# Routed experts' blocks with the loop cut at another place and four row buffers

## What was changed

The order of steps for a block becomes `turn_x b+1`, `fetch b+2`, `down b-1`, `turn b`, `up b+1`, with `up 0` in the lead. There are four row buffers instead of two, with a semaphore each; a fetch of block b waits until DVE has made h of block b-3 (its semaphore counts to b-2), where it waited until the row numbers of block b-2 had been copied. Register loads are made by `expert_of`: in a turn of the loop, one ahead of the first `down`, one behind each `down`, and one behind the first `up`. What is cut at the end joins two semaphores of the first set-up into one and changes nothing in the loop.

```diff
--- before.py
+++ after.py
@@ -353,6 +353,7 @@
 
 SLOTS = 80
 RESULTS = 4
+ROWS = 4
 KINDS = 3
 ROW = D + 1
 ZERO_FILLS = 10
@@ -362,8 +363,8 @@
 class Steps:
 
 
-    def __init__(self, count, tile, lead, trail, each=2):
-        self.count, self.tile, self.lead, self.trail, self.each = count, tile, lead, trail, each
+    def __init__(self, count, tile, lead, trail, each=2, cycle=2):
+        self.count, self.tile, self.lead, self.trail, self.each, self.cycle = count, tile, lead, trail, each, cycle
         self.turns = (count - 4) // each
         assert self.turns * each == count - 4
 
@@ -375,13 +376,13 @@
     def pair(self, it):
         yield "turn_begins", None, None
         for j in range(self.each):
-            yield from self.tile(self.each * it + 2 + j, j % 2, False, False)
+            yield from self.tile(self.each * it + 2 + j, (2 + j) % self.cycle, False, False)
 
     def rest(self):
         yield "turn_begins", None, None
-        yield from self.tile(self.count - 2, 0, False, False)
-        yield from self.tile(self.count - 1, 1, False, True)
-        yield from ((what, self.count - 1, 1) for what in self.trail)
+        for t in (self.count - 2, self.count - 1):
+            yield from self.tile(t, t % self.cycle, False, t == self.count - 1)
+        yield from ((what, self.count - 1, (self.count - 1) % self.cycle) for what in self.trail)
 
 
 def router_tile(t, par, first, last):
@@ -405,14 +406,15 @@
         yield "down", t - 1, 1 - par
 
 
-def block_tile(b, par, first, last):
-    yield "up", b, par
+def block_tile(b, row, first, last):
     if not last:
-        yield "turn_x", b + 1, 1 - par
-        yield "fetch", b + 2, par
+        yield "turn_x", b + 1, (row + 1) % ROWS
+        yield "fetch", b + 2, (row + 2) % ROWS
     if not first:
-        yield "down", b - 1, 1 - par
-    yield "turn", b, par
+        yield "down", b - 1, (row - 1) % ROWS
+    yield "turn", b, row
+    if not last:
+        yield "up", b + 1, (row + 1) % ROWS
 
 
 class SparseMoe:
@@ -433,7 +435,7 @@
         self.shared_chunks = -(-2 * inter // P)
         self.router = Steps(TILES, router_tile, ("norm", "turn_x"), ())
         self.shared = Steps(TILES, shared_tile, ("norm", "turn_x", "scatter"), ("turn", "down"))
-        self.blocks = Steps(SLOTS, block_tile, ("fetch0", "fetch1", "turn_x"), ("down",), 4)
+        self.blocks = Steps(SLOTS, block_tile, ("fetch0", "fetch1", "turn_x", "up"), ("down",), 4, ROWS)
 
         self.zeroed = k.sem("moe0_zeroed")
         self.var_ready = k.sem("moe0_var_ready")
@@ -463,11 +465,10 @@
         self.dve_step = k.sem("moe0_dve_step")
 
         self.scattered = [k.sem(f"moe0_scattered{i}") for i in range(2)]
-        self.fetched = [k.sem(f"moe0_fetched{i}") for i in range(2)]
+        self.fetched = [k.sem(f"moe0_fetched{i}") for i in range(ROWS)]
         self.kept = [k.sem(f"moe0_kept{i}") for i in range(RESULTS)]
         self.stored = [k.sem(f"moe0_stored{i}") for i in range(2)]
         self.carried = k.sem("moe0_carried")
-        self.ids_read = k.sem("moe0_ids_read")
 
     def buffers(self, sb):
         inter = self.inter
@@ -495,7 +496,7 @@
         self.silu = sb("moe0_silu", [P, 2, inter])
         self.h = sb("moe0_h", [P, 2, 2 * inter])
         self.hT = sb("moe0_hT", [P, 2, self.shared_chunks, P])
-        self.rows = sb("moe0_rows", [P, 2, ROW])
+        self.rows = sb("moe0_rows", [P, ROWS, ROW])
         self.home = sb("moe0_home", [P, RESULTS], U32)
         self.result = sb("moe0_result", [P, RESULTS, D])
         self.y = sb("moe0_y", [P, 2, D])
@@ -587,29 +588,26 @@
 
 
 
-    experts = [None]
-
-    def load_expert(b):
-        experts.append(pe.value_load(m.table[0:1, bass.ds(b, 1)], min_val=0, max_val=E - 1))
-
-    done = [0]
-
-    def block(what, b, par):
+    experts, place = {}, [0]
+
+    def expert_of(b, ahead):
+        at = b if isinstance(b, int) else place[0] + ahead
+        if at not in experts:
+            experts[at] = pe.value_load(m.table[0:1, bass.ds(b, 1)], min_val=0, max_val=E - 1)
+        return experts[at]
+
+    def block(what, b, row):
+        par = row % 2 if row is not None else None
         if what == "turn_begins":
             experts.clear()
-            done[0] = 0
+            place[0] = 0
         if what == "turn_x":
-            pe.wait_ge(m.fetched[par], (b - par) * 8 + 16)
+            pe.wait_ge(m.fetched[row], (b - row) * (16 // ROWS) + 16)
             if begun(b - 1):
                 pe.wait_ge(m.xT_ready, 2 * TILES + b - 1)
-            turn(k.bank[:, par, :], m.rows[:, par, :], m.xT_full)
+            turn(k.bank[:, par, :], m.rows[:, row, :], m.xT_full)
         if what == "up":
-            if not experts:
-                load_expert(b - 1)
-            if done[0] == 0:
-                load_expert(b)
-            done[0] += 1
-            expert = experts[done[0]]
+            expert = expert_of(b, 1)
             pe.wait_ge(m.xT_ready, 2 * TILES + b + 1)
             if begun(b - 1):
                 pe.wait_ge(m.bh_ready, b - 1)
@@ -617,8 +615,9 @@
                 last = nc.tensor.matmul(k.bank[:, 2 + par, 0:2 * inter], m.xT[:, par, c, :],
                                         cols(m.w_up[:, c, :], expert, 2 * inter), start=(c == 0), stop=(c == KD - 1))
             last.then_inc(m.bup_full, 1)
-            if done[0] < (2 if isinstance(b, int) else m.blocks.each):
-                load_expert(b + 1)
+            if begun(b):
+                expert_of(b - 1, 0)
+            place[0] += 1
         if what == "turn":
             pe.wait_ge(m.bh_ready, b + 1)
             if begun(b - 1):
@@ -628,7 +627,7 @@
                                            m.h[:, par, c * m.half:(c + 1) * m.half], k.ident[:])
             last.then_inc(m.hT_full, 1)
         if what == "down":
-            expert = experts[done[0] if isinstance(b, int) and b == SLOTS - 1 else done[0] - 1]
+            expert = expert_of(b, -1)
             pe.wait_ge(m.hT_ready, TILES + b + 1)
             if begun(b - 1):
                 pe.wait_ge(m.by_ready, b - 1)
@@ -638,6 +637,8 @@
                                         w_down[0:m.half, bass.ds(expert * 2 * D + c * D, D)],
                                         start=(c == 0), stop=(c == 1))
             last.then_inc(m.y_full, 1)
+            if not isinstance(b, int) or b + 2 < SLOTS:
+                expert_of(b + 2, 1)
 
     go_through(m.blocks, pe, block)
 
@@ -825,7 +828,7 @@
                             ALU.mult).then_inc(m.bh_ready, 1)
             if begun(b - RESULTS + 1):
                 dve.wait_ge(m.kept[r], (b - r) * 4)
-            v.tensor_copy(m.home[:, r:r + 1], m.rows[:, par, D:ROW].bitcast(U32)).then_inc(m.ids_read, 1)
+            v.tensor_copy(m.home[:, r:r + 1], m.rows[:, row, D:ROW].bitcast(U32))
         if what == "down":
             dve.wait_ge(m.y_full, TILES + b + 1)
 
@@ -886,14 +889,15 @@
         sp.wait_ge(m.scattered[par], 16 * TILES)
     sorted_in = m.sorted_in.rearrange("(s p) d -> s p d", p=P)
 
-    def block(what, b, par):
+    def block(what, b, row):
         if what in ("fetch0", "fetch1"):
             i = int(what[5])
             sp.dma_start(m.rows[:, i, :], sorted_in[i]).then_inc(m.fetched[i], 16)
         if what == "fetch" and not (isinstance(b, int) and b >= SLOTS):
 
-            sp.wait_ge(m.ids_read, b - 1)
-            sp.dma_start(m.rows[:, par, :], sorted_in[bass.ds(b, 1)].rearrange("o p d -> p (o d)")).then_inc(m.fetched[par], 16)
+            if begun(b - ROWS + 2):
+                sp.wait_ge(m.bh_ready, b - ROWS + 2)
+            sp.dma_start(m.rows[:, row, :], sorted_in[bass.ds(b, 1)].rearrange("o p d -> p (o d)")).then_inc(m.fetched[row], 16)
 
     go_through(m.blocks, sp, block)
...
```

More of the change, by code:

```diff
@@ L926, in __init__ @@
         self.tables = k.sem("attn_tables")
-        self.tables_step = k.sem("attn_tables_step")
         self.var_ready = k.sem("attn_var_ready")
@@ L1381, in attention_pool @@
     g.memset(m.mask_q[:], 0.0)
-    g.memset(m.mask_k[:], 0.0).then_inc(m.tables_step, 1)
-    pool.wait_ge(m.tables_step, 1)
+    g.memset(m.mask_k[:], 0.0).then_inc(k.table_step, 1)
+    pool.wait_ge(k.table_step, 2)
     g.affine_select(out=m.mask_q[:], in_=m.mask_q[:], compare_op=ALU.is_ge, fill=MASKED, base=0,
@@ L2214, in program @@
         consts = k.consts = sem("consts")
-        consts_step = sem("consts_step")
+        k.table_step = sem("table_step")
         k.stored = sem("stored")
@@ L2285, in _ @@
         def _(pool):
-            nc.gpsimd.memset(k.ident[:], 0.0).then_inc(consts_step, 1)
+            nc.gpsimd.memset(k.ident[:], 0.0).then_inc(k.table_step, 1)
             nc.gpsimd.memset(k.minus_half[:], -0.5).then_inc(consts, 1)
-            pool.wait_ge(consts_step, 1)
+            pool.wait_ge(k.table_step, 1)
             nc.gpsimd.affine_select(out=k.ident[:], in_=k.ident[:], compare_op=ALU.not_equal, fill=1.0, base=0,
```

## The computation

```python
scores = softmax(t @ gate_w.T)                    # t: 4096 x 256
weights, indices = top_k(scores, 2)               # 16 experts
for e in range(16):
    w_e = sum(where(indices == e, weights, 0.0))
    y = y + ((silu(t @ w1[e].T) * (t @ w3[e].T)) @ w2[e].T) * w_e[:, None]    # inner size 176
z = swiglu(t, sw1, sw3, sw2)                      # the shared expert
```

## Baseline

| | |
|---|---|
| time, median of 3 runs | 2264.89 us (2263.42 to 2267.68) |
| the profiled execution's own time | 2262.32 us |
| its span in the trace | 2260.5 us |
| PE busy | 2044.2 us, 90% of the span |
| DVE, ACT, POOL busy | 58%, 33%, 14% |
| chain of work that ended last | PE 77%, DVE 9%, issue 6%, DMA 4% |
| L617 (`up` of the blocks), PE MATMUL x320 | 114.5 us busy, 25.9 us idle before |
| L637 (`down` of the blocks), PE MATMUL x320 | 89.3 us busy, 0.6 us idle before |
| `moe_rows<-sorted_in` transfers | 80 of 128.5 KB |

### Profiler output for the unedited kernel

One profiled execution on the slowest core, in us unless ns is written; L12 is line 12 of the kernel. 1 busy time (PEld: TensorE's weight loads), 2 busy tenths in 40 slices (PEclk: granted clock), 3 DMA queues, 4 the chain that ended last, 5 costly groups with the idle time before them and its releaser, 6 DMA issues.

```text
span 2260.5 us, 34928 instructions
## 1 busy us (share of the span) xinstructions
PE 2044.2 (90%) x10162; PEld 1455.7 (64%) x10211; DVE 1316.9 (58%) x3916; ACT 740.8 (33%) x1495; POOL 306.3 (14%) x459
## 2 busy tenths in 40 slices
PE   7999999997689888885579999999999999999998
PEld 3544454443667655553367887778777787777887
DVE  3565655553533222223667777777777777777653
ACT  1233323332234322322433443334333343333321
POOL 1000000001055333333000010011100011000000
PEclk7899989988599999998779999999999999999999
DMA  9800000000022222223111101111011110111100
GB/s 347 159 1 0 0 0 0 0 0 1 0 81 93 76 77 77 74 77 143 66 52 52 57 6 56 56 52 56 5 56 56 52 45 16 56 56 38 43 20 32
DMA packets 75462, 120.74 MB, mean 53 GB/s; under 512 B 18420, under 2 KB 59508, under 8 KB 74868
## 3 DMA queue, kind: packets, MB, share of 16 engines
q1 hardware_dynamic: 68468, 100.93, 14.1%
q0 software_dynamic: 6912, 18.92, 2.3%
HBM read 81.73 MB, written 38.08 MB: 53 GB/s over the span
## 4 chain that ended last, share of the span: by engine, by line
PE 77%; DVE 9%; issue 6%; DMA 4%; ACT 3%; POOL 1%; SPq 0%; DVEq 0%; POOLq 0%; ACTq 0%
PE bank L184 20%; PE bank L193 10%; PE bank L1146 5%; PE bank L1175 5%; DMA moe_rows<-sorted_in 3%; PE bank L561 3%; PE bank L1185 3%; PE bank L617 2%; PE bank L1624 2%; PE bank L1108 2%; DVE conv L1845 2%; PE bank L579 2%; PE bank L637 2%; PE bank L524 2%; PE bank L1212 2%
## 5 line engine op out<-in xcount | busy, mean ns | idle before, releaser
L184 PE MATMUL bank<-moe_xT,up_w 128*128 128x256 f32 x2304 | 552.3, 383 | 0.0
L184 PEld LDWEIGHTS bank<-moe_xT,up_w 128*128 128x128 f32 x2304 | 433.9, 190 | 69.7 <-issue 11.4
L193 PE MATMUL bank<-down_w,moe_hT 128*128 128x256 f32 x1152 | 306.5, 389 | 34.0 <-ACT moe_y L230 18.4
L227 ACT ACTIVATE moe_silu<-bank 128x256 f32<-128x256 f32 x288 | 110.7, 384 | 636.2 <-PE bank L184 636.2
L193 PEld LDWEIGHTS bank<-down_w,moe_hT 128*128 128x128 f32 x1152 | 203.9, 190 | 74.2 <-issue 28.8
L1325 DVE TENSOR_REDUCE q_slots<-bank 128x4 f32<-128x1024 f32 (+1 forms) x96 | 116.3, 1221 | 124.9 <-PE bank L1146 124.9
L1251 ACT ACTIVATE probs<-bank 128x1024 f32<-128x1024 f32 x96 | 98.4, 1025 | 201.8 <-PE bank L1175 201.8
L617 PE MATMUL bank<-up_w,moe_xT 128*128 x320 | 114.5, 481 | 25.9 <-issue 25.3
L1146 PE MATMUL bank<-kT,qT 16*128 16x256 f32 (+1 forms) x1024 | 124.9, 376 | 0.0
L1866 DVE TENSOR_TENSOR_SCAN m<-bank,delta 128x256 f32<-128x256 f32 x128 | 86.6, 676 | 61.8 <-PE bank L1663 60.5
L824 DVE TENSOR_TENSOR moe_h<-moe_silu,bank 128x176 f32<-128x176 f32 x80 | 27.0, 337 | 152.6 <-ACT moe_silu L696 149.9
(11 more groups left out here) (293 smaller groups left out, 3226.9 us busy)
## 6 DMA issues: line engine op xcount, KB each, us to landing
up_w<-comb_rows SPq DMA_DIRECT2D x32, 768.0 KB, 5.2
comb_got<-results SPq DMA_DIRECT2D x16, 768.0 KB, 7.8
moe_rows<-sorted_in SPq DMA_DIRECT2D x80, 128.5 KB
sorted_in<-zero SPq DMA_DIRECT2D x10, 1024.0 KB, 10.3
down_w<-comb_rows SPq DMA_DIRECT2D x16, 512.0 KB, 7.6
up_w<-in_up SPq DMA_DIRECT2D x2, 3168.0 KB, 14.5
up_w<-in_up SPq DMA_DIRECT2D x2, 2304.0 KB, 13.0
results<-moe_y SPq DMA_DIRECT2D x32, 128.0 KB
```

The source lines that it names most:

```text
L184: last = mm(k.bank[:, UP_BANK + i % 3, half * S:(half + 1) * S], m.w_up[:, c, at + half * m.inter:at + (half + 1) * m.inter], m.xT[:, par, ...
L193: last = mm(k.bank[:, SUM_BANK, j * D:(j + 1) * D], m.hT[:, i % 3, j * P:(j + 1) * P], m.w_down[:, m.expert(i), :], start=(i == 0 and j == ...
L227: nc.scalar.activation(m.silu[:, i % 3, :], k.bank[:, UP_BANK + i % 3, 0:S], ACT.Silu).then_inc(m.silu_ready, 1)
```

## A guess before measuring

PE was taken to bound the routed blocks. Hiding 22 us at the loop's turn and removing 17 us of waits for rows sum to 39 us: 2264.9 - 39 = 2226 us, between 2211 and 2244.

## Timing with the edit

New time over old: 0.9766, so faster.

| | before | after |
|---|---|---|
| time, median | 2266.28 us (2263.42 to 2269.0, 4 runs) | 2211.57 us (2210.12 to 2214.13, 4 runs) |
| ratio | | 0.9766, 95% interval 0.9749 to 0.9783 |
| span of the profiled execution | 2260.5 us | 2211.1 us |
| first to last `up` product of the blocks | 770.6 to 1041.9 us | 772.3 to 992.6 us |
| one turn of the loop (four blocks), median of the starts of `up` | 13.63 us | 10.97 us |

The time fell by 54.7 us where 39 were forecast (by 51.5 us when the two were measured again on another chip); it ends half a microsecond above the low end of the range. The spans of the two profiled executions differ by 49.4 us, and 19 turns that are 13.63 - 10.97 = 2.66 us shorter are 51 us: in these traces all of the gain lies in the blocks' loop.

A forecast was written before the change was run, and what follows sets the result against it.

The forecast's parts named there:

- PE bounds the stretch and idles there: In the routed blocks, about 771 to 1045 us, PE is busy 84.41 of 100 us; all idle time about 43 us.
- The turn's end costs 25.3 us, of which 22 can be hidden behind the up product: At the loop's turn, PE stands 25.3 us before the up product, 20 times; moving the loop's cut hides 22 us.
- The row waits cost 16.8 us: In the routed blocks, PE waits 16.8 us for fetched row blocks, 37 times; four row buffers remove all of it.
- The two terms add: In the blocks' loop, 22 us hidden at the turn and 17 us of waiting for rows sum to 39 us.
- A load behind each down product might stick out by 0.55 us: In each of 80 blocks, a register load outlasting the 1.13 us product returns 44 us, giving 2270 us; slower 0.03.

## Afterwards

### Why the forecast was right in direction and too small

The cause of the outcome: a turn of the blocks' loop became 2.66 us shorter, 13.63 to 10.97 us, in 19 turns, because PE no longer waits for a block's rows, and hardly any longer for the register loads at the turn's head. It took both halves of the change. Four row buffers alone gave 2263.5 us and the moved cut alone 2261.5 us, against 2262.3 us before; together they gave 2211.6 us. The forecast was 39 us and the gain 54.7 (51.5 in a second measurement); that the time still fell into the range, 0.6 us above its low end, is partly luck.

Two lines of PE's timeline in the kernel before, on which the reading of the row waits below rests: an up product, behind which the row transposes start at 907.41, and the row transposes behind the up product of 911.52.

```profile
905.41 1.45 PE L617 MATMUL bank<-up_w,moe_xT 128*128 x4
...
913.29 0.44 PE L524 MATMUL bank<-ident,moe_rows 128*128 128x128 f32 x2 [0.43 <-DMA moe_rows<-sorted_in]
```

- **PE bounds the stretch and idles there.** Right: PE went from 84.41 to 98.47 busy us of 100, and no other engine took over as the limit.
- **The turn's end costs 25.3 us, of which 22 can be hidden behind the up product.** Right in kind: the idle time at the turn's end fell from 1.30 to 0.17 us. The loads were the most of it: with all of them left out of the kernel before it took 2228.6 us and no such idle time was left; with four buffers, the old cut and no loads a turn still lost 0.43 us beside the branch.
- **The row waits cost 16.8 us.** They went, as forecast, but this is the term that was mis-sized. Idle time counts from the modelled end of the product before, but in a dense stretch the next product starts before that end. The row transposes start about 1.21 us after the up product where nothing waits, and 2.00 and 1.77 us after it where they waited: 0.79 and 0.56 us late, 1.35 us a turn, 26 us in 19 turns. An experiment bears this out: with no register loads in either kernel, four row buffers instead of two took the stretch from 235.3 to 207.6 us, 27.8 us, where the idle time put down to rows had been 17.1 us. The turn's end read in the same way is 1.69 us from transposes to up product where 0.22 is usual: 1.47 us late, 28 us, not 25.3. Late starts in the kernel before add up to 54 us; idle time gave 42. The kernel after still loses about 0.9 us a turn against four blocks of 2.52 us; the kernel before had a part of this too (a block of 2.79 us in each turn), and how the rest of the gain divides between the two terms is not shown.
- **The two terms add.** This step was wrong, though the sum did not suffer for it, because both halves came together. With the row buffers alone the row waits went, and the wait at the turn's end grew from 1.30 to 1.83 us. From the branch to the up product PE's sequencer takes 2.27 us in both kernels; while PE waited for rows, its sequencer had got past the gate product and to the branch 0.58 us ahead of PE's last transposes, and without that wait only 0.05 us ahead. After 13 of these gaps the granted clock fell to 0.83 over 10 us, the block behind took 4.27 us instead of 2.90, and 18 us went back. With one of the two loads left out, so that the gap was 0.94 us, the clock stayed at 1.00 and the kernel gained 33 us; with two more products in the gap the clock stayed at 1.00 too and the kernel was 22.8 us faster. With the moved cut alone the load stood behind a wait for rows and began when that ended: 0.49 us for rows and then 0.71 us for the load.
- **A load behind each down product might stick out by 0.55 us.** It did not: in the kernel after two of a turn's four blocks take 2.59 and 2.52 us, and with loads only there, into registers that keep their values, all take 2.53 to 2.59 us, against 2.49 without any loads, at most 0.1 us each. What still costs in the kernel after lies at the head of a turn, 3.1 and 2.8 us for two blocks: with the loads there moved away, into kept registers, the kernel became 13.9 us faster.

### What to carry to other kernels

Read a wait's price from start to start against a turn without the wait, not from idle totals, which were 12 us too low here. Two waits on one in-order sequencer are not two separate gains: taking one away can lengthen the other, and the test is each half alone. Loads that feed addresses stood best, in this kernel, behind a product that the engine was still busy with and in registers that live through the loop, so that none stood at the loop's head.

### What the hardware showed that was not expected

- The granted clock fell behind 13 of 17 gaps of 1.83 to 1.85 us (four row buffers alone), behind one of 18 gaps of about 1.30 us in the kernel before, and behind none of 0.94 us (one load left out) or 0.86 us behind added work. It fell twice with the moved cut alone, once behind waits of 0.56 and 0.94 us in one block. The products behind such a gap ran in part at the lower of the two levels, 1.2 GHz: an up product took 2.66 us instead of 1.35. Adding 1.1 us of work to each turn saved 22.8 us.
- PE's compare-and-branch took 207 to 208 ns, those of ACT and POOL 45. The Trainium skill, "Advanced Engine Details and Errata", section Control Flow Timing, gives about 108 ns for a compare-and-branch; the trace differs on both sides, and it decides.
- A register load with bounds holds PE's sequencer for 0.64 to 0.83 us in the kernel before, of which the load itself is 0.30 us; a plain load into a register that is kept lets the next instruction start 0.36 to 0.39 us after it began.
